# Attention scores by pairs of heads: one 128-row product per pair in place of two 64-row products, with block-diagonal latent queries

## The chip, the cores and the metric

The kernel runs as one program on the 8 NeuronCores of one Trainium2 chip. Each core owns 4 of the 32 sequences (256 tokens) and writes its own part of the output; there is no exchange between cores. A run's time is the device time of its slowest core, in microseconds, and a kernel's time is the median of its runs.

## What is computed

Two transformer layers on `x` (32 sequences of 64 tokens, 256 wide): a quantized cross attention and a ternary feed-forward, then a latent attention and a second feed-forward. The change is in the third of these four parts:

```python
# heads H = 16, HD = 128, latent KVC = 64, query latent QC = 96, rotated part R = 64
kv_c = kv @ W_kvc;  q_c = q @ W_dq
q_nope = (q_c @ W_uq).reshape(b, lq, H, HD);  q_rope = _rope((q_c @ W_qr).reshape(b, lq, H, R))
k_nope = (kv_c @ W_uk).reshape(b, lk, H, HD); k_rope = _rope(kv_c @ W_kr)
scores = (einsum(q_nope, k_nope) + einsum(q_rope, k_rope)) / sqrt(HD + R)   # per head, 64 queries x 64 keys
attn = softmax(where(good, scores, -1e30));  out = einsum(attn, v) @ W_o
```

Each sequence attends to its own 64 context tokens only. The kernel never forms `k_nope`: it folds `W_uq` and `W_uk` of each head into one 96 x 64 matrix (`wqk`), so that a head's unrotated scores are the product of a 64-wide latent query and the compressed keys `kv_c`.

## The kernel before

The program has four stages, each a block in which every engine has its own hand-written queue of instructions; between blocks all engines meet. The stages are `l0_keys_values`, `l0_attention`, `l0_project_ffn` (output projection and feed-forward of the first layer) and `l1_attention_ffn` (the last attention and feed-forward). A core's 256 tokens are NT = 2 tiles of 128 rows, and BO = 4 sequences ("batches", `b`) of S = 64. H1 = 16 heads are HP = 8 pairs.

**Operands of the scores.** `kvT` [128, 2, 256] holds the compressed keys block-wise: `kvT[0:64, 0]` and `kvT[64:128, 1]` are the same keys, the rest is zero. `L1Prepare.clear` zeroes it on GpSimd (L763) and `move_compressed` copies the two halves on ScalarE (L801) early in `l0_attention`, at n = 3 of 32 steps. `spread` makes the rotated keys `kT1` and the values `kv` from it, at the end of that stage.

**`l0_project_ffn` (L1090 on).** Four queues matter. GpSimd quantizes the groups of the last feed-forward's weights: `round_quotients(n)` (two instructions, L638 and L639) and `detour(n)` (three, L653 to L655), in the order rounding 0, rounding 1, detour 0, rounding 2, detour 1, rounding 3, detour 2, detour 3. ScalarE has `signs(n)` between them (L645, which needs rounding n; detour n needs it in turn), in a fixed order with its other work: `signs(0)`, a table load, `signs(1)`, the root for the norm (`clips`, L1156), two moves of folded query weights (L830), `round_rows(0)`, two moves of folded values, `move_rows(0)`, `signs(2)`, `round_rows(1)` (L1162), `move_rows(1)`, then the gated activations. TensorE turns tile t only after `round_rows(t)`. `fold_queries` (L824) multiplies the query and key weights of 16 heads: 96 stationary columns, 64 moving.

**The last stage, in order on TensorE.** (1) Query projections: for g = 0 to 3, four heads at a time, two products into banks `ps_q[0]` and `ps_q[1]` (rotated part, L1672) and one into `ps_q[2]` (latent part, L1676). VectorE multiplies each rotated part with the table `q_tab` into `qr` (L1545, eight instructions, semaphore `rope_ready`); ScalarE copies the latent part into `qn` (L1482, four instructions, `nope_ready`), with head pairs stacked: partitions 0 to 63 are the even head, 64 to 127 the odd one. (2) `score(b)` for b = 0 to 3: for each head h = 2p + r, two matmuls accumulate in rows 64r to 64r + 63 of the pair's block of `ps_s[b]`: the rotated part `qr[:, h]` with `kT1` (L1688), the latent part `qn[:, p]` with `kvT[:, r]` (L1689); the zero half of `kvT` removes the other head. The queries are the stationary operand, the 64 keys move. An fp32 matmul of this kind shows in the trace as two weight loads and two matmul records. (3) `turn_probs(0)`, a turn of weight group 4 (`turn_groups`, L664), `turn_probs(1)` (L1697), `weigh(0)`, `weigh(1)` (L1703), the first half of `project(0)` (L1708), `turn_probs(2)`, `turn_probs(3)`, the rest of `project(0)`, `weigh(2)`, `weigh(3)`, a turn of group 5, `project(1)`, and then the feed-forward.

**Beside it.** VectorE runs `shift(b)`: scale and mask (L1551), row maximum (L1553), for b = 0 and 3 also the subtraction (L1557), then `divide(b - 1)`: row sum (L1561), reciprocal (L1563), for b = 3 the division (L1568). GpSimd runs roundings 4 and 5 and detour 4, the subtraction of batches 1 and 2 (L1656), the division of batches 0 to 2 (L1663), and last detour 5. ScalarE: exponentials of batches 0 and 1, `move_probs(0)` (L1492), exponential 2, `move_probs(1)`, exponential 3, `move_out(0)`, `move_out(1)` (L1496), and so on. `flat` joins all free dimensions of a tile into one.

## Time and profile before

| | us |
|---|---|
| median of 3 runs | 273.77 (273.62 to 275.63) |
| the profiled execution | 274.68 |
| span of its slowest core (core 2) | 272.9 |
| spans of all cores | 268.7 to 272.9 |
| TensorE busy / weight loads | 199.7 (73%) / 136.9 (50%) |
| VectorE busy | 208.8 (77%) |
| ScalarE busy | 167.4 (61%) |
| GpSimd busy | 141.5 (52%) |
| last stage, from the first query projection to the end (core 2) | 215.6 to 272.9 |

A span runs from a core's first to its last instruction. PE is TensorE's matmuls, PEld its weight loads (they overlap), DVE VectorE, ACT ScalarE, POOL GpSimd. Busy shares are means over stages with different limits, so they don't say what bounds a stage; for that one follows, stage by stage, which instruction waited for which.

### The profile page before, as it was taken

What the parts mean: (1) busy time and instruction counts of PE and PEld (TensorE: products, weight loads), DVE (VectorE), ACT (ScalarE), POOL (GpSimd) and SP (SyncE); (2) the same over time, 40 slices, a digit from 0 to 9 for tenths busy, and PEclk for the clock granted to TensorE, in tenths of its full rate; (3) what the DMA queues carried; (4) which work ended last, traced back from release to release, by engine and by line L of the source; (5) the groups of instructions that cost most, each with busy time, mean ns of one, the idle gap of its engine ahead of it and who ended that gap; (6) DMA issues with size and microseconds to landing.
All of it is one profiled execution on the core that took longest, in us unless ns stands there. A gap on an engine that the chain in (4) does not pass through costs nothing. (4 is left out here: it accounts for less than half of the span.)

```text
span 272.9 us, 4690 instructions; the slowest of 8 cores (268.7 to 272.9 us)
## 1 busy us (share of the span) xinstructions
PE 199.7 (73%) x1780; PEld 136.9 (50%) x1801; DVE 208.8 (77%) x409; ACT 167.4 (61%) x201; POOL 141.5 (52%) x96
## 2 busy tenths in 40 slices
PE   0679999344659566956586668874676899899995
PEld 0556865141335344534353456721264789566474
DVE  0489498667998989998989998962986346955885
ACT  1031948726999888888988892766863253546310
POOL 4000000031258594998896576999996393790000
PEclk9999889959977979797977979997777799999999
DMA  4999602952899997799986000400000000000001
GB/s 87 168 220 327 219 1 37 297 147 79 196 313 286 274 247 241 228 292 191 220 277 194 4 0 7 112 0 0 2 0 0 4 0 2 2 0 2 0 0 38
DMA packets 12981, 32.18 MB, mean 118 GB/s; under 512 B 1792, under 2 KB 8000, under 8 KB 10816
## 3 DMA queue, kind: packets, MB, share of 16 engines
q1 hardware_dynamic: 10624, 30.32, 38.8%
q0 software_dynamic: 2336, 1.57, 4.9%
q8 instruction: 14, 0.23, 0.3%
q14 instruction: 7, 0.06, 0.1%
HBM read 33.07 MB, written 0.39 MB: 123 GB/s over the span
## 5 line engine op out<-in xcount | busy, mean ns | idle before, releaser
L1073 POOL TENSOR_SCALAR probsT<-words 128x2048 bf16<-128x2048 uint8 x31 | 58.6, 1898 | 29.2 <-DVE words L911 14.4
L1026 ACT ACTIVATE probs<-scores,exp_bias 128x2048 uint8<-128x2048 f32 x32 | 63.9, 1997 | 5.8 <-DVE exp_bias L1002 5.7
L996 DVE CUSTOM_DVE_ANT_0 scores<-ps_s,kstep_wide,top_scores 128x1024 f32<-128x1024 f32 x32 | 43.0, 1344 | 6.3 <-PE ps_s L937 3.7
L937 PE MATMUL ps_s<-kT,qT 128*128 128x512 bf16 x113 | 40.5, 437 | 5.8 <-DVE top_scores L996 3.4
L996 DVE CUSTOM_DVE_ANT_0 scores<-ps_s,kstep_wide,q_step 128x1024 f32<-128x1024 f32 x32 | 40.9, 1279 | 2.3 <-PE ps_s L937 1.2
L947 PE MATMUL ps_w<-ident,probs 128*128 128x128 bf16 x244 | 22.3, 244 | 26.9 <-ACT probs L1026 19.0
L947 PEld LDWEIGHTS ps_w<-ident,probs 128*128 128x128 bf16 x244 | 18.0, 111 | 40.6 <-ACT probs L1026 23.3
L351 PE MATMUL ps_k<-w_qkv,condT 128*128 128x256 f32 x64 | 18.5, 454 | 9.0 <-DMA condT<-in_condT 9.0
L913 ACT ACTIVATE words<-ps_w 128x1024 uint16<-128x1024 uint16 x20 | 20.3, 1017 | 7.4 <-PE ps_w L947 7.4
L961 PEld LDWEIGHTS ps_o<-v_int,probsT 128*128 128x128 bf16 x512 | 18.3, 100 | 10.9 <-issue 4.5
L351 PEld LDWEIGHTS ps_k<-w_qkv,condT 128*128 128x128 f32 x64 | 14.7, 233 | 12.3 <-issue 9.6
L961 PE MATMUL ps_o<-v_int,probsT 128*128 128x16 bf16 x512 | 18.0, 171 | 1.5 <-ACT kvT L801 1.5
L504 POOL TENSOR_SCALAR vT<-vT 128x2048 bf16<-128x2048 int8 x1 | 2.9, 2873 | 30.1 <-DVE vT L590 30.1
L638 POOL TENSOR_TENSOR g_hat<-g_w,g_inv 128x1024 bf16<-128x1024 bf16 x6 | 12.3, 2044 | 8.9 <-POOLq L1148 6.5
L378 PE MATMUL ps_v<-condT,w_qkv 128*128 128x512 f32 x32 | 15.4, 627 | 0.0
L654 POOL TENSOR_TENSOR g_hat<-g_hat,g_w 128x1024 bf16<-128x1024 bf16 x6 | 13.4, 2233 | 0.5
L655 POOL TENSOR_TENSOR g_w<-g_w,g_hat 128x1024 bf16<-128x1024 bf16 x6 | 13.4, 2230 | 0.5
L937 PEld LDWEIGHTS ps_s<-kT,qT 128*128 128x128 bf16 x128 | 9.6, 104 | 7.7 <-DVE top_scores L996 5.8
L653 POOL TENSOR_TENSOR g_hat<-g_hat,g_scale 128x1024 bf16<-128x1024 bf16 x6 | 12.3, 2054 | 0.1
L152 DVE BATCH_NORM_STATS2 stats_ln<-x 128x6 f32<-128x256 f32 x8 | 3.3, 425 | 10.1 <-DMA x<-in_x 9.9
L501 POOL TENSOR_SCALAR q_rows<-q 128x512 bf16<-128x512 int8 x1 | 0.6, 618 | 18.9 <-DVE q L517 18.9
L1545 DVE TENSOR_TENSOR a_qr<-ps_aq,q_tab 128x512 f32<-128x512 f32 x8 | 5.5, 692 | 5.5 <-PE ps_aq L1672 5.4
(272 smaller groups left out, 459.3 us busy)
## 6 DMA issues: line engine op xcount, KB each, us to landing
kstep_wide<-kstep_rows_dram SPq DMA_DIRECT2D x16, 1024.0 KB, 7.9
condT<-in_condT SPq DMA_DIRECT2D x4, 512.0 KB, 11.8
w_o<-in_W_oH SPq DMA_DIRECT2D x4, 512.0 KB, 9.5
w<-in_L_ffn_w1T SPq DMA_DIRECT2D x1, 1024.0 KB, 16.0
w<-in_L_ffn_w2T SPq DMA_DIRECT2D x1, 1024.0 KB, 16.2
w<-in_L_ffn_w3T SPq DMA_DIRECT2D x1, 1024.0 KB, 17.9
g_w<-in_L_ffn_w_gate_up POOLq DMA_DIRECT2D x1, 1024.0 KB, 24.2
uqT<-in_W_uqT SPq DMA_DIRECT2D x1, 768.0 KB, 8.8
```

The costliest lines, as they stand in the source:

```text
L351: last = pe.matmul(ps_k[:, i, :], condT[:, b, tok], w[:, b, D:2 * D], start=(b == 0), stop=(b == KB - 1))
L378: last = pe.matmul(ps_v[n % 2][:], w[:, b, 2 * D + c * P:2 * D + (c + 1) * P], condT[:, b, j * 512:(j + 1) * 512], start=(b == 0), stop=(b ...
L638: link(pool.tensor_tensor(k.g_hat[:, two], k.g_w[:, n], k.g_inv[:, n].unsqueeze(2).to_broadcast([P, NGR, GROUP]), ALU.mult))
L654: link(pool.tensor_tensor(hat, hat, w, ALU.subtract))
L655: pool.tensor_tensor(w, w, hat, ALU.add).then_inc(k.g_made, 1)
L913: eng.activation(to, source, ACT.Copy).then_inc(words_by_act, 1)
L937: last = pe.matmul(ps_s[m % SLOTS][:, j * 512:(j + 1) * 512], k.qT[:, t, h, :], k.kT[:, h // HEADS, cols], start=True, stop=True)
L947: last = pe.transpose(to, words_of[:, b * P:(b + 1) * P], k.ident16[:])
L961: last = pe.matmul(k.ps_o[:, n * HD0:(n + 1) * HD0], probsT[:, n % BUFS, b, r, :], k.v_int[:, b, r, h * HD0:(h + 1) * HD0], start=(b + r = ...
L996: vec.tensor_tensor_reduce(rows[:, n % NEGS, half], ps_s[m % SLOTS][:], k.kstep[:, h % STEPS, half], k.q_step[:, t, h:h + 1], -3e38 if c = ...
L1026: act.activation(probs[:, n % BUFS, :], rows[:, n % NEGS, :], ACT.Exp, bias=bias[:, n % BUFS:n % BUFS + 1], accum_out=k.expsum[:, n:n + 1] ...
L1073: pool.tensor_scalar(probsT[:, n % BUFS], flat(words[:, n % WORD_BUFS]).bitcast(U8).rearrange("p (b n r) -> p b r n", r=2, n=P), 1.0, 0.0, ...
```

## The change

The rotated queries `qr` are laid out by pair and batch ([P, HP, BO, 2, S]), so that two heads' 64 queries lie side by side and form one 128-wide stationary operand. The latent queries `qn` get the shape [P, HP, BO, 2, S] too, and are block-diagonal: the even head's queries on partitions 0 to 63 in columns 0 to 63 of each block of 128, the odd head's on partitions 64 to 127 in columns 64 to 127, zero elsewhere. The keys `kvT` lose their blocks and hold the same keys in both halves. `score(b)` then makes 2 matmuls a pair instead of 4. ScalarE copies each group's latent queries in two instructions of 64 partitions. The zeros of `qn` are written by two memsets at the head of GpSimd's queue in `l0_project_ffn`, each followed by a wait for itself; `qn` is therefore allocated before that stage. The memset of `kvT` goes away, and its copy becomes one instruction of 128 partitions.

```diff
-    k.kvT = k.sb_later("kvT", [P, 2, OWN])
+    k.kvT = k.sb_later("kvT", [P, OWN])
...
     def clear(self, pool):
         pool.memset(self.k.kv[:], 0.0).then_inc(self.cleared, 1)
-        pool.memset(self.k.kvT[:], 0.0).then_inc(self.cleared, 1)
...
     def move_compressed(self, act):
         act.wait_ge(self.kv_made, 1)
-        act.wait_ge(self.cleared, 2)
-        for r in range(2):
-            rows = slice(r * KVC, (r + 1) * KVC)
-            last = act.activation(k.kvT[rows, r, :], self.ps_c[rows], ACT.Copy)
-        last.then_inc(self.kvT_ready, 1)
+        act.activation(k.kvT[:], self.ps_c, ACT.Copy).then_inc(self.kvT_ready, 1)
 
     def move(self, act):
         act.wait_ge(self.kv_turned, 1)
+        act.wait_ge(self.cleared, 1)
...
         @block.gpsimd
         def _(pool):
+            for r in range(2):
+                pool.memset(k.qn[r * KVC:(r + 1) * KVC, :, :, 1 - r, :], 0.0).then_inc(qn_cleared, 1)
+                pool.wait_ge(qn_cleared, r + 1)
             round_quotients(k, pool, 0)
...
-    qr = k.sb("a_qr", [P, H1, OWN])
-    qn = k.sb("a_qn", [P, HP, OWN])
+    qr = k.sb("a_qr", [P, HP, BO, 2, S])
+    qn = k.qn
...
                 act.wait_ge(q_made, 3 * g + 3)
-                act.activation(qn[:, 2 * g:2 * (g + 1), :], ps_q[2][:], ACT.Copy).then_inc(nope_ready, 1)
+                for r in range(2):
+                    rows = slice(r * KVC, (r + 1) * KVC)
+                    last = act.activation(qn[rows, 2 * g:2 * (g + 1), :, r, :],
+                                          ps_q[2][rows].rearrange("p h (b s) -> p h b s", s=S), ACT.Copy)
+                last.then_inc(nope_ready, 1)
...
-                vec.tensor_tensor(qr[:, 2 * n:2 * n + 2, :].rearrange("p h (b s) -> p h b s", s=S), ps_q[n % 2][:].rearrange("p h (b s) -> p h b s", s=S),
+                vec.tensor_tensor(qr[:, n].rearrange("p b h s -> p h b s"), ps_q[n % 2][:].rearrange("p h (b s) -> p h b s", s=S),
                                   k.q_tab[:].unsqueeze(1).unsqueeze(1).to_broadcast([P, 2, BO, S]), ALU.mult).then_inc(rope_ready, 1)
...
             def score(b):
                 keys = slice(b * S, (b + 1) * S)
-                for h in range(H1):
-                    if b == 0 and h % 4 == 0:
-                        pe.wait_ge(rope_ready, h // 2 + 2)
-                        pe.wait_ge(nope_ready, h // 4 + 1)
-                    p, r = divmod(h, 2)
-                    to = ps_s[b][r * S:(r + 1) * S, p, :]
-                    pe.matmul(to, qr[:, h, keys], k.kT1[:, keys], start=True, stop=False)
-                    last = pe.matmul(to, qn[:, p, keys], k.kvT[:, r, keys], start=False, stop=True)
+                for p in range(HP):
+                    if b == 0:
+                        pe.wait_ge(rope_ready, p + 1)
+                        pe.wait_ge(nope_ready, p // 2 + 1)
+                    to = ps_s[b][:, p, :]
+                    pe.matmul(to, flat(qr[:, p, b]), k.kT1[:, keys], start=True, stop=False)
+                    last = pe.matmul(to, flat(qn[:, p, b]), k.kvT[:, keys], start=False, stop=True)
                 last.then_inc(scored, 1)
```

## Rows read from the trace of the kernel before

**Rows 1.** The list of cores: span, mean granted TensorE clock

```profile
core 1: 268.7 us, clock 0.907
...
core 2: 272.9 us, clock 0.896
```

**Rows 2.** The chain that ended last, core 2: start us, us, what

```profile
215.60 1.97 PE ps_aq L1672 x8
...
228.30 0.70 DVE a_sm L1551
```

**Rows 3.** The timeline, score loads: start us, us, engine, line, op, tiles, count, [idle]

```profile
226.13 0.20 PEld L1688 LDWEIGHTS ps_as<-kT,a_qr 128*64 128x64 f32 x4 [0.33 <-DVE a_qr L1545]
...
233.47 0.25 PEld L1689 LDWEIGHTS ps_aq<-kvT,a_qn 128*64 128x64 f32 x4
```

**Rows 4.** The timeline, VectorE's scaling of batch 0's and batch 3's scores

```profile
228.30 0.69 DVE L1551 SCALAR_TENSOR_TENSOR a_sm<-ps_as,mask 128x512 f32<-128x512 f32 x1 [2.23 <-PE ps_as L1689]
...
234.61 0.64 DVE L1551 SCALAR_TENSOR_TENSOR a_sm<-ps_aq,mask 128x512 f32<-128x512 f32 x1
```

**Rows 5.** The timeline of the stage before: GpSimd's and ScalarE's queues

```profile
168.85 1.90 POOL L638 TENSOR_TENSOR g_hat<-g_w,g_inv 128x1024 bf16<-128x1024 bf16 x1 [2.24 <-POOLq L928]
...
176.35 0.29 ACT L1156 ACTIVATE f_clip<-mv_ln,const 128x2 f32<-128x2 f32 x1 [0.36 <-DVEq L1245]
...
183.89 1.04 POOL L639 TENSOR_SCALAR g_q<-g_hat 128x1024 int8<-128x1024 bf16 x1
...
184.97 1.06 ACT L645 ACTIVATE g_hat<-g_q 128x1024 bf16<-128x1024 int8 x1 [3.32 <-POOL g_q L639]
```

**Rows 6.** The timeline: weight loads elsewhere; the second is core 1's

```profile
173.04 2.93 PEld L824 LDWEIGHTS ps_fh<-ukT,uqT 128*96 128x96 f32 x32
...
207.50 0.97 PEld L1405 LDWEIGHTS ps_fh<-w_dq,f_xcT 128*128 128x128 f32 x8 [0.75 <-ACT f_xcT L1224]
...
164.76 0.51 PEld L961 LDWEIGHTS ps_o<-v_int,probsT 128*128 128x128 bf16 x16
```

**Rows 7.** Windows; third column from the end: granted clock; second row: core 1's

```profile
173.20:175.80 2.60, 2.60 (x33) 2.55 (x31) 2.39 (x7) 2.15 (x3) 2.51 (x3) 1.00 0.26 104
...
207.40:208.80 1.40, 1.30 (x14) 1.30 (x15) 0.59 (x4) 0.05 (x1) 0.00 (x0) 1.00 0.00 0
...
226.00:230.00 4.00, 4.00 (x132) 3.87 (x133) 1.70 (x4) 1.88 (x2) 1.88 (x1) 1.00 0.01 4
```

**Rows 8.** The timeline behind the scores, all engines

```profile
237.62 1.04 POOL L1663 TENSOR_TENSOR a_probs<-a_ex,a_total 128x512 f32<-128x512 f32 x1 [1.62 <-DVE a_total L1563]
...
238.84 2.21 DVE L1568 TENSOR_TENSOR a_probs<-a_ex,a_total 128x512 f32<-128x512 f32 x1
...
239.20 1.99 PE L1708 MATMUL ps_as<-wvo,a_oT 128*128 128x256 f32 x8 [0.69 <-ACT a_oT L1496]
...
241.36 0.47 PEld L1697 LDWEIGHTS ps_aq<-ident,a_probs 128*128 128x128 f32 x4
...
243.12 2.12 POOL L655 TENSOR_TENSOR g_w<-g_w,g_hat 128x1024 bf16<-128x1024 bf16 x1
...
246.20 1.99 PE L1708 MATMUL ps_as<-wvo,a_oT 128*128 128x256 f32 x8 [0.20 <-ACT a_oT L1496]
```

**Rows 9.** Groups by form, GpSimd: line, op, shapes, count, busy us, mean ns, idle

```profile
L498 POOL MEMSET q_rows<- 128x2304 f32 x1 | 2.0, 2017 | 0.3 <-POOLq L199 0.3
...
L763 POOL MEMSET kvT<- 128x512 f32 x1 | 0.5, 515 | 0.0
...
L504 POOL TENSOR_SCALAR vT<-vT 128x2048 bf16<-128x2048 int8 x1 | 2.9, 2873 | 30.1 <-DVE vT L590 30.1
```

**Rows 10.** The timeline: a copy of latent queries, and TensorE on the same bank

```profile
221.06 0.60 ACT L1482 ACTIVATE a_qn<-ps_aq 128x512 f32<-128x512 f32 x1 [1.05 <-PE ps_aq L1676]
...
222.37 0.84 PEld L1676 LDWEIGHTS ps_aq<-qc,wqk 96*128 96x128 f32 x4
```

**Rows 11.** Waits, 80 to 160 us: in total, times, longest

```profile
ACT probs L1026 <- DVE exp_bias L1002: 3.1, 7, 0.7
```

More of the change, by code:

```diff
@@ L786, in spread @@
         for j in range(2):
-            last = pe.matmul(self.ps_k[:, j, :], self.w_kr[:, j, :], k.kvT[0:KVC, 0, :], start=True, stop=True)
+            last = pe.matmul(self.ps_k[:, j, :], self.w_kr[:, j, :], k.kvT[0:KVC, :], start=True, stop=True)
         last.then_inc(self.raw_made, 1)
@@ L790, in spread @@
             for r in range(2):
-                last = pe.matmul(self.ps_v[r * S:(r + 1) * S, b, :], k.kvT[0:KVC, 0, b * S:(b + 1) * S], k.ident[0:KVC, 0:KVC],
+                last = pe.matmul(self.ps_v[r * S:(r + 1) * S, b, :], k.kvT[0:KVC, b * S:(b + 1) * S], k.ident[0:KVC, 0:KVC],
                                  start=True, stop=True)
@@ L1143, in l0_project_ffn @@
               "h_turned hT_by_act hT_by_vec projected added")
-    centred, xc_turned, xcT_ready, qc_made, qc_scaled, qc_turned = k.sems("a0", "centred xc_turned xcT_ready qc_made qc_scaled qc_turned")
+    centred, xc_turned, xcT_ready, qc_made, qc_scaled, qc_turned, qn_cleared = k.sems(
+        "a0", "centred xc_turned xcT_ready qc_made qc_scaled qc_turned qn_cleared")
     gains_loaded, = k.sems("gains", "loaded")
@@ L1816, in build @@
     k.qc = k.sb_later("qc", [QC, OWN], scope=k.folding)
+    k.qn = k.sb_later("a_qn", [P, HP, BO, 2, S], scope=k.folding)
     l0_project_ffn(k)
```

## The prediction, made before the change was run

> **What bounds the kernel now.** I read the list of cores first: core 2 is the slowest, at 272.9 us, and core 1 the quickest, with 4.2 us between them [rows 1]. The profiled execution took 274.68 us, so 1.8 us lie around the slowest core's span. The chain that ended last comes next. It can be followed back only to 215.6 us, where the last stage opens; from there TensorE carries it through the query projections and the first batch's scores, and at 228.30 us it passes to VectorE's softmax work [rows 2]. So the scores of batch 0 are on the path; those of batches 1 to 3 are not yet.
>
> The timeline of TensorE in the score loop: the first weight load begins at 226.13 us, the last group of four at 233.47 us, and all 256 load and matmul pairs (4 batches, 32 matmuls each, two passes per fp32 matmul) lie between them [rows 3]. The last group ends at 233.72 us, less 0.14 for one load: 7.45 us over 255 steps, 29 ns a record, 1.87 us a batch. VectorE starts on batch 0 at 228.30 us, 0.30 us after those 1.87 us, and on batch 3 at 234.61 us, 2.1 us a batch [rows 4]. TensorE needs 1.87 us a batch, VectorE 2.1: VectorE paces this stretch, with little to spare.
>
> For the stage before, the chain says nothing, so I followed the waits of ScalarE. GpSimd opens that stage at 168.85 us and works without a hole through nine instructions (rounding of groups 0 and 1, the detour of group 0, rounding of group 2) to 184.93 us; ScalarE's third `signs` has idled 3.32 us for exactly this [rows 5]. Behind it in ScalarE's queue stands the rounding of token tile 1 (`round_rows(1)`), and on that the turning of tile 1 on TensorE, its gate and up products and all of the rest of the stage. GpSimd's chain of group quantization is thus the path here, though it has nothing to do with attention.
>
> **The score matmuls.** The change halves the number: 8 pairs, 2 matmuls, 2 passes make 32 records a batch in place of 64. But each stationary operand is now 128 queries wide instead of 64. The moving operand stays at 64 columns. What does such a record cost? The trace has no 128-wide fp32 load with 64 moving columns, but two near neighbours, both at full clock (1.00) as is the score loop [rows 6, 7]. `fold_queries` (L824) loads 96 wide and moves 64: 32 loads in 2.93 us, less 0.165 for one, over 31 steps is 89 ns. L1405 on core 1 loads 128 wide and moves 96: 8 loads in 0.97 us, less 0.19, over 7 steps is 111 ns. The wider load costs more than the 64-wide pair does, and the first row says it isn't the moving side: 64 moving columns there still take 89 ns. Today two half-width loads, which alternate between the lower and the upper half of the output, take 58 ns for both, so each half must be taking its own 58 ns beside the other. The change merges the halves and gives up this side-by-side work. I take 111 ns, the row whose load width is the same; scaled from L824 by width it would be 119 ns (1.0 us more over 128 records), and the lower end is 58 ns, if the moving 64 columns set the pace (below, rival A).
>
> The Trainium skill (TensorE: Matmul & The Clock Gate, LDWEIGHTS) has a load cost its column count over 1.2 per ns, 107 ns for 128 columns, whatever the rows. L824 and L1405 lie 4 to 9 ns above that; by the rule alone the 128 records would take 13.7 us instead of 14.2 and the sum would be 0.5 us lower.
>
> So a batch takes 32 x 0.111 = 3.55 us where it took 1.87, and TensorE, no longer VectorE, sets the pace. VectorE's starts become 226.13 + 0.30 + 3.55 per batch: 229.98, 233.53, 237.08, 240.63 us. The last was 234.61: 6.0 us late.
>
> **What is queued behind.** TensorE turns no probabilities before all scores are issued, now at 240.33 us. The turns of batch 0, weight group 4 and batch 1 (0.44 us each, as four loads of L1697 stand 0.11 us apart [rows 8]) follow at once, since those probabilities are long there. ScalarE's order then decides: its exponential of batch 3 stands ahead of the two moves of the weighed outputs. Batch 3's scores are scaled, reduced and shifted by 242.7 us, its exponential runs to 243.5 us, the two moves to 244.7, and the first output projection starts at 244.75 instead of 239.20 us: +5.55. The division of batch 2 on GpSimd starts 3.01 us after VectorE's last start, as before, so 6.0 us late, and with it the last group's three instructions and VectorE's division of batch 3, which beside them takes 2.21 us: about 247.1 us. TensorE wants it at 241.36 + 5.55 = 246.9: 0.2 more. GpSimd's last group was ready at 245.24 us and the projection of tile 1 waited for ScalarE to 246.20, so of its 6.0 us all but 0.1 goes into slack [rows 8]. Together 5.7 us on the end.
>
> **The clearing of the latent queries.** Two memsets are put ahead of GpSimd's first instruction in the stage before, each 64 partitions by 2048 elements, each waited for. Of the memsets in the trace, 2304 elements take 2.02 us and 512 take 0.515 [rows 9]. The line through them is 0.09 us plus 0.84 ns an element: 1.80 us for 2048. With the 0.08 us gaps of this queue, 2 x 1.88 = 3.75 us. The rows are whole-width and contiguous; the new ones are in runs of 64 elements on half the partitions. Below, half the price if half the partitions counted (1.9); above, the dearest GpSimd operation over 2048 elements, 2.87 us each (5.9) [rows 9]. I take 3.75, since the nearest rows are memsets. It has no cover: the queue is full to 184.93 us. ScalarE's square root of the norm (176.35 us) had 0.4 us of slack to its second `signs`, so tile 0 comes 3.4 us later, into the 3.32 us hole that itself moves by 3.75: free. Tile 1 and all behind it move by 3.75 us.
>
> **Small parts.** The latent queries are now copied in two 64-partition halves per group, at most 0.60 us more each. Group 1's copy starts at 221.06 us and would end at 222.25; TensorE's next use of that bank is at 222.37 [rows 10]: covered by 0.1 us. The last copy (226.24 us) now ends by 227.4, and pair 6, which waits for it, is reached at 228.8. The rotation's products are written in another order, same count: nothing. Early on, one memset (0.5 us on GpSimd) and one of two copies of 0.37 us on ScalarE go away; in the steady loop behind them ScalarE still waits for VectorE 7 times, 3.1 us [rows 11], so VectorE, whose work is untouched, absorbs it: 0, at best -0.4. TensorE idles 0.33 us ahead of its first score [rows 3]; if that goes, -0.3; if half of it does, -0.15, which I leave out.
>
> **Sum.** 5.7 + 3.75 = +9.4 us: 274.68 becomes 284.1 us; the median shown (273.77) is 0.9 us lower, so 283.2 us.
>
> **Rivals.**
> A, the moving columns set the pace: 58 ns a record, 1.86 us a batch, scores as before. Only the clearing is paid: +3.75, 277.5 us. For it: the count of columns times passes is unchanged. Against it: L824 at 89 ns with the same 64 moving columns. 7 in 100.
> B, the clearing lies off the path, because tile 0 or the folds are what the stage waits for: +5.7, 279.5 us. Against it: the 3.32 us idle row. 8 in 100.
> C, on the other side, not slower by 1%: a record costs a fixed issue time whatever its width, 29 ns today, so that half the records take half the time, 0.93 us a batch. VectorE's pace keeps the later batches, so the gain is the first batch's 0.94 and part of the 0.33 us hole, against 3.75: +2.6, 276.4 us. It decides from 29 ns a record downward. For it: bf16 loads of full width in L961 go 16 in 0.51 us, less 0.10 over 15 steps, 27 ns [rows 6]. Against it: L824 and L1405, the only fp32 rows, are three to four times that. 6 in 100.
> The Trainium skill (TensorE: Matmul & The Clock Gate, back-to-back issue gap) gives 1 to 64 moving columns one flat cost, its floor of about 25 ns, which would be case C; the same page keeps its fast weight load from FP32, which would explain why L961 is quick and L824 is not.
> D, dearer: memsets of 2.87 us (+2.1), or records at 119 ns (+1.0), or TensorE at the lower clock in more of the stage before, where core 2's 4.2 us against core 1 show how much phase can cost: 286.5 us or more. 9 in 100.
> My forecast, 280 to 286.5 us: 70 in 100.
>
> **How the numbers follow.** 283.2 us is the likeliest case. The range leaves out A and C (13 in 100) and the dear end of D (some 7), and takes in B at 279.5 us: 279.0 to 286.5 us. About 1% (2.7 us) is what a measurement of this kernel can tell from no change. C's 6 in 100 lie around that edge: within it 0.04, and 0.02 for faster, should the clearing be cheap as well; the rest, 0.94, is slower.
>
> **What would show it.** The score loads at 32 a batch, 111 ns apart, and VectorE's four starts 3.55 us apart; 89 or 58 ns between them would break the first term. GpSimd's two memsets of 1.8 us at the opening of the stage, and ScalarE's third `signs` 3.75 us later against that opening, with its idle still above 3 us; were that idle gone, B is right. The stretch from the stage's opening to TensorE's first query projection (168.85 to 215.60 us) grows by 3.75, from there to the end by 5.7. If the last stage grew less although the records cost 111 ns, the slack behind the scores is what I misjudged.

## The result and the profile after

The changed kernel takes 285.15 us (median of 4 runs, 283.11 to 286.61) against 274.55 us for the kernel before on the same chip (4 runs, 273.62 to 275.63). In some executions the cores of one die run at a lower granted clock and the time is longer, as in one of these four (285.47 us), so ratios here go by the undisturbed runs alone, whose median is 284.8 us. The ratio is 1.037, with a 95% interval of 1.029 to 1.045: some 10.2 us more. The forecast was 283.2 us, or +9.4 us on the profiled execution; the profiled executions are 274.68 and 284.84 us, +10.2 us.

First the list of cores of the changed kernel (span, mean granted clock), core 1 as in [rows 1] and the slowest, now core 5:

```profile
core 1: 277.5 us, clock 0.902
...
core 5: 283.0 us, clock 0.890
```

The chain of waits reaches back only into the last stage here too, so I cut each core's span at the two marks the prediction had named: GpSimd's first instruction of the stage before, and TensorE's first query projection. All numbers are differences of timeline rows and spans, in us.

| stretch | before, slowest core | after, slowest core | before, median core | after, median core |
|---|---|---|---|---|
| up to the stage's first GpSimd instruction | 168.85 | 169.97 | 168.5 | 167.6 |
| from there to the first query projection | 46.75 | 50.17 | 45.6 | 49.9 |
| from there to the end | 57.3 | 62.9 | 57.4 | 62.9 |
| of the last: first score load to first turn | 7.87 | 14.34 | | |

So the last stage grew by 5.6 us and the stage before by 3.4 us on the slowest cores, by 4.3 us on the median ones. The remaining 1.1 us of the slowest core lie ahead of both, where the median core got no slower: the core that happens to be last is another one.

**The score loop.** The timeline of TensorE's weight loads after, core 5, columns as in [rows 3]:

```profile
230.36 0.41 PEld L1691 LDWEIGHTS ps_as<-kT,a_qr 128*128 128x128 f32 x2
...
230.91 0.30 PEld L1691 LDWEIGHTS ps_as<-kT,a_qr 128*128 128x128 f32 x2
...
244.53 0.30 PEld L1692 LDWEIGHTS ps_aq<-kvT,a_qn 128*128 128x128 f32 x2
244.70 0.48 PEld L1700 LDWEIGHTS ps_ap<-ident,a_probs 128*128 128x128 f32 x4
```

There is no idle mark on the first row, where [rows 3] had 0.33 us: TensorE runs straight from the projections into the scores. The loop lasts 14.34 us, 112 ns for each of 128 records, against 29 ns for each of 256 before. VectorE's four scalings, to be held against [rows 4]:

```profile
234.29 0.69 DVE L1555 SCALAR_TENSOR_TENSOR a_sm<-ps_as,mask 128x512 f32<-128x512 f32 x1 [3.69 <-PE ps_as L1692]
...
237.87 0.69 DVE L1555 SCALAR_TENSOR_TENSOR a_sm<-ps_as,mask 128x512 f32<-128x512 f32 x1 [1.43 <-PE ps_as L1692]
...
241.44 0.69 DVE L1555 SCALAR_TENSOR_TENSOR a_sm<-ps_aq,mask 128x512 f32<-128x512 f32 x1 [1.33 <-PE ps_aq L1692]
...
245.01 0.69 DVE L1555 SCALAR_TENSOR_TENSOR a_sm<-ps_aq,mask 128x512 f32<-128x512 f32 x1 [1.33 <-PE ps_aq L1692]
```

They stand 3.57 us apart, and each but the first has idled 1.3 to 1.4 us for TensorE; the last row of [rows 4] had no idle at all. A window in the loop of core 5 (columns: window, its length, then busy us and instructions of PE, PEld, DVE, ACT and POOL, then granted clock, DMA share, GB/s) shows TensorE full at clock 1.00 with the others nearly empty:

```profile
235.00:240.00 5.00, 5.00 (x47) 5.00 (x47) 3.44 (x6) 0.63 (x1) 0.58 (x1) 1.00 0.02 3
```

**The stage before.** The timeline of core 5, GpSimd's and ScalarE's queues and the products they lead to, against [rows 5]:

```profile
169.97 3.65 POOL L1314 MEMSET a_qn<- 64x2048 f32 x2 [2.68 <-POOLq L924]
173.71 1.92 POOL L638 TENSOR_TENSOR g_hat<-g_w,g_inv 128x1024 bf16<-128x1024 bf16 x1
...
176.72 2.33 POOL L638 TENSOR_TENSOR g_hat<-g_w,g_inv 128x1024 bf16<-128x1024 bf16 x1
...
181.19 0.28 ACT L1153 ACTIVATE f_clip<-mv_ln,const 128x2 f32<-128x2 f32 x1
...
184.98 1.12 PE L1349 MATMUL ps_ft<-ident,f_q 128*128 128x128 f32 x4 [3.96 <-ACT f_q L1159]
...
190.07 1.06 ACT L645 ACTIVATE g_hat<-g_q 128x1024 bf16<-128x1024 int8 x1 [3.25 <-POOL g_q L639]
...
205.99 2.56 PE L1385 MATMUL ps_fh<-ident,f_hg 128*128 128x128 f32 x16 [1.93 <-DVE f_hg L1279]
...
212.08 2.12 POOL L655 TENSOR_TENSOR g_w<-g_w,g_hat 128x1024 bf16<-128x1024 bf16 x1
...
220.14 1.97 PE L1676 MATMUL ps_aq<-qc,wqr 96*128 96x256 f32 x8 [1.62 <-PEq L1145]
```

The two memsets take 3.65 us and the gap behind them 0.09: 3.74 us, where 3.75 was forecast. ScalarE's third `signs` (L645 at 190.07) comes 20.10 us after the stage's opening instead of 16.12, +3.98 us; the other 0.24 us are GpSimd's own instructions, which now overlap other VectorE work (the second L638 took 2.33 us). Its idle is 3.25 us, so the hole stayed. The last row of GpSimd's queue ends at 214.20, 44.2 us after the opening; before, it was 40.2.

The stage can be cut once more, where TensorE turns the hidden values of the feed-forward (L1385, whose line number is the same in both kernels). The row of the kernel before, core 2:

```profile
200.88 3.03 PE L1385 MATMUL ps_fh<-ident,f_hg 128*128 128x128 f32 x16 [1.91 <-DVE f_hg L1282]
```

It stands 32.0 us after the stage's opening, and 36.0 after the change: +4.0 us. That holds on each of the eight cores (32.0 to 32.1 before, 36.0 to 36.1 after). What differs from core to core lies behind this row: from it to the first query projection it is 12.3 to 14.7 us before (median 13.6) and 13.4 to 14.7 after (13.8). The slowest core before had 14.7 of them, at a mean granted clock of 0.65; the quickest, core 1, had 12.3 at 1.00.

**Behind the scores**, the rows that answer to [rows 8]:

```profile
248.06 1.04 POOL L1667 TENSOR_TENSOR a_probs<-a_ex,a_total 128x512 f32<-128x512 f32 x1 [3.09 <-DVE a_total L1567]
...
248.93 1.99 PE L1711 MATMUL ps_as<-wvo,a_oT 128*128 128x256 f32 x8 [0.69 <-ACT a_oT L1500]
...
249.21 2.30 DVE L1572 TENSOR_TENSOR a_probs<-a_ex,a_total 128x512 f32<-128x512 f32 x1 [0.44 <-POOL a_probs L1667]
...
251.56 0.42 PEld L1700 LDWEIGHTS ps_aq<-ident,a_probs 128*128 128x128 f32 x4 [0.44 <-DVE a_probs L1572]
...
256.35 1.99 PE L1711 MATMUL ps_as<-wvo,a_oT 128*128 128x256 f32 x8
```

Counted from each kernel's first projection (215.60 and 220.14), the first output projection came at 23.60 and now comes at 28.79 us: +5.19, the forecast 5.55 less the idle 0.33 ahead of the first score, which is gone. The turn of batch 3 waits 0.44 us for VectorE's division (0.2 was forecast), and the projection of tile 1 starts 5.6 us later on the same count.

### The profile page after: what moved, and what is told of

Its sections match the earlier page's. It is cut to its first block and busy times, and to the rows that moved or that the text cites. A ratio compares the mean times of both kernels' runs of the same rounds, so it can differ in the third digit from the quotient of the medians.

```text
span 283.0 us, 4464 instructions; the slowest of 8 cores (277.5 to 283.0 us)
## 1 busy us (share of the span) xinstructions
PE 208.5 (74%) x1673; PEld 141.7 (50%) x1673; DVE 207.6 (73%) x409; ACT 169.7 (60%) x204; POOL 144.8 (51%) x97
## 5 line engine op out<-in xcount | busy, mean ns | idle before, releaser
L933 PE MATMUL ps_s<-kT,qT 128*128 128x512 bf16 x128 | 46.1, 453 | 2.7 <-DVE top_scores L992 1.6
L351 PE MATMUL ps_k<-w_qkv,condT 128*128 128x256 f32 x64 | 16.1, 409 | 9.7 <-DMA condT<-in_condT 9.5
L351 PEld LDWEIGHTS ps_k<-w_qkv,condT 128*128 128x128 f32 x64 | 13.1, 207 | 12.3 <-issue 10.3
L638 POOL TENSOR_TENSOR g_hat<-g_w,g_inv 128x1024 bf16<-128x1024 bf16 x6 | 12.7, 2120 | 6.2 <-POOLq L1145 5.9
L378 PE MATMUL ps_v<-condT,w_qkv 128*128 128x512 f32 x32 | 14.5, 597 | 0.0
L655 POOL TENSOR_TENSOR g_w<-g_w,g_hat 128x1024 bf16<-128x1024 bf16 x6 | 13.1, 2175 | 0.5
L653 POOL TENSOR_TENSOR g_hat<-g_hat,g_scale 128x1024 bf16<-128x1024 bf16 x6 | 12.3, 2056 | 0.1
L645 ACT ACTIVATE g_hat<-g_q 128x1024 bf16<-128x1024 int8 x6 | 6.3, 1054 | 8.4 <-POOL g_q L639 8.4
```

The costliest lines, as they stand in the source:

```text
L351: last = pe.matmul(ps_k[:, i, :], condT[:, b, tok], w[:, b, D:2 * D], start=(b == 0), stop=(b == KB - 1))
L378: last = pe.matmul(ps_v[n % 2][:], w[:, b, 2 * D + c * P:2 * D + (c + 1) * P], condT[:, b, j * 512:(j + 1) * 512], start=(b == 0), stop=(b ...
L638: link(pool.tensor_tensor(k.g_hat[:, two], k.g_w[:, n], k.g_inv[:, n].unsqueeze(2).to_broadcast([P, NGR, GROUP]), ALU.mult))
L655: pool.tensor_tensor(w, w, hat, ALU.add).then_inc(k.g_made, 1)
L933: last = pe.matmul(ps_s[m % SLOTS][:, j * 512:(j + 1) * 512], k.qT[:, t, h, :], k.kT[:, h // HEADS, cols], start=True, stop=True)
```

## The experiments

Every kernel here was compared with the kernel before on its own chip (medians 275.14 us for the first four, 275.34 us for the next four, 276.01 us for the last).

### 1. The clearing alone, in the kernel before

```diff
@@ the stage before, GpSimd
+            for r in range(2):
+                pool.memset(k.qn[r * KVC:(r + 1) * KVC, :, :, 1 - r, :], 0.0).then_inc(qn_cleared, 1)
+                pool.wait_ge(qn_cleared, r + 1)
             round_quotients(k, pool, 0)
@@ the last attention
-    qn = k.sb("a_qn", [P, HP, OWN])
+    qn = flat(k.qn[:])[:, 0:HP * OWN].rearrange("p (h n) -> p h n", n=OWN)
```

> The kernel before with the two memsets alone, at the head of GpSimd's queue; scores as before. My theory (the quantization chain on GpSimd is the path of that stage): 3.65 us of memsets plus two gaps go straight to the end, +3.5 us (+1.3%), with TensorE's score records still 29 ns apart. Rival B (the chain is off the path, and the whole loss of the change, 10 us, is the scores'): no change, within 0.5 us.

Measured: 279.96 us, ratio 1.018 (1.010 to 1.027). The stage before is 49.4 to 50.6 us long on the eight cores (median 50.1, 45.6 before), the last stage 57.3 and the score loop 7.87 us as before. The timeline of its core 7:

```profile
170.49 3.65 POOL L1318 MEMSET a_qn<- 64x2048 f32 x2 [2.47 <-POOLq L928]
...
190.59 1.06 ACT L645 ACTIVATE g_hat<-g_q 128x1024 bf16<-128x1024 int8 x1 [3.61 <-POOL g_q L639]
```

The two memsets alone put the third `signs` 20.1 us behind the opening, as in the changed kernel, and cost 1.8% of the changed kernel's 3.7%. The stage grows by 4.5 us where 3.5 were expected. Rival B, the clearing off the path, falls.

### 2. The changed kernel with the clearing at the tail of GpSimd's queue

```diff
-            for r in range(2):
-                pool.memset(k.qn[r * KVC:(r + 1) * KVC, :, :, 1 - r, :], 0.0).then_inc(qn_cleared, 1)
-                pool.wait_ge(qn_cleared, r + 1)
             round_quotients(k, pool, 0)
...
                 detour(k, pool, n)
+            for r in range(2):
+                pool.memset(k.qn[r * KVC:(r + 1) * KVC, :, :, 1 - r, :], 0.0).then_inc(qn_cleared, 1)
+                pool.wait_ge(qn_cleared, r + 1)
```

> The changed kernel with the two memsets at the tail of GpSimd's queue of that stage, where the engine idled 5.9 us before the last stage. My theory: the clearing costs nothing there, and what is left against the kernel before is the scores' term, +5.6 us (+2.0%); against the changed kernel -3.5 us. Rival B: the place of the memsets doesn't matter, so it stays at about +10 us.

Measured: 281.03 us, ratio 1.020 (1.010 to 1.031). The stage before is back at 44.5 to 46.2 us; the last one is 62.9 us on six cores, as in the changed kernel (64.6 on the two others, whose query projections took 11.91 us instead of 10.22, at a granted clock of 0.86). GpSimd's queue on core 3:

```profile
211.30 3.65 POOL L1319 MEMSET a_qn<- 64x2048 f32 x2
...
215.98 1.90 POOL L638 TENSOR_TENSOR g_hat<-g_w,g_inv 128x1024 bf16<-128x1024 bf16 x1 [1.02 <-POOLq L1145]
```

The same 3.65 us of clearing cost nothing here: GpSimd still idles 1.0 us behind it. What is left is the price of the scores, and with experiment 1 (1.8% and 2.0%) it makes up the whole.

### 3. The changed kernel with the stationary operand cut in half again

```diff
-                    to = ps_s[b][:, p, :]
-                    pe.matmul(to, flat(qr[:, p, b]), k.kT1[:, keys], start=True, stop=False)
-                    last = pe.matmul(to, flat(qn[:, p, b]), k.kvT[:, keys], start=False, stop=True)
+                    for r in range(2):
+                        to = ps_s[b][r * S:(r + 1) * S, p, :]
+                        pe.matmul(to, qr[:, p, b, r], k.kT1[:, keys], start=True, stop=False)
+                        last = pe.matmul(to, qn[:, p, b, r], k.kvT[:, keys], start=False, stop=True)
```

> The changed kernel, layouts and memsets kept, but each pair's two matmuls cut back into four with 64 stationary columns, the two heads' halves in turn. My theory (the width of the load sets the pace, and two half-width loads run side by side): 64 records a batch, 29 ns apart, scores as long as before (1.87 us a batch), and the total is the clearing's alone, +3.5 us. Rival (the new layout, the strided queries or the zeros, slows the products): records slower than 29 ns and a total nearer +10 us.

Measured: 280.02 us, ratio 1.019 (1.012 to 1.026). The layout, the doubled keys and the clearing are those of the changed kernel, the stage before is as long as there (49.4 to 50.1 us), but the score loop takes 7.88 us again and the last stage 57.3. The loads of core 1:

```profile
232.00 0.20 PEld L1692 LDWEIGHTS ps_as<-kT,a_qr 128*64 128x64 f32 x4 [0.33 <-DVE a_qr L1549]
...
232.22 0.25 PEld L1692 LDWEIGHTS ps_as<-kT,a_qr 128*64 128x64 f32 x4
```

From the start of the first row to that of the second are eight records (four of L1692, four of L1693) in 0.22 us. So the whole 5.6 us of the last stage comes from merging the two halves into one wide load, and nothing of it from the new layout or the two-part copies on ScalarE; even the 0.33 us hole is back. Twice as many instructions with half the width take 7.88 us instead of 14.34.

### 4. The kernel before with the even heads first, then the odd ones

```diff
-                for h in range(H1):
-                    if b == 0 and h % 4 == 0:
-                        pe.wait_ge(rope_ready, h // 2 + 2)
-                        pe.wait_ge(nope_ready, h // 4 + 1)
-                    p, r = divmod(h, 2)
+                for i in range(H1):
+                    r, p = divmod(i, HP)
+                    h = 2 * p + r
+                    if b == 0 and i < HP and i % 2 == 0:
+                        pe.wait_ge(rope_ready, i + 2)
+                        pe.wait_ge(nope_ready, i // 2 + 1)
```

> The kernel before with only the order of the heads in a batch changed: the 8 even heads first (all in the lower half of the output), then the 8 odd ones. Same records, same work. My theory (today's 29 ns are two halves side by side, each 58 ns): neighbours now share a half, so 58 ns a record, 3.7 us a batch, and +5.9 us (+2.2%) in total. Rival C' (a record costs a fixed 29 ns issue time): no change at all.

Measured: 280.22 us, ratio 1.022 (1.011 to 1.034). Instructions, shapes and bytes are those of the kernel before; only the halves of the output no longer alternate. The loads of core 5, the first and the last row of the loop:

```profile
226.38 0.20 PEld L1689 LDWEIGHTS ps_as<-kT,a_qr 128*64 128x64 f32 x2
...
239.60 0.20 PEld L1689 LDWEIGHTS ps_aq<-kT,a_qr 128*64 128x64 f32 x2
```

The loop takes 13.82 us, 54 ns for each of 256 records; VectorE's scalings start 3.38 us apart; the last stage is 62.5 us long, 5.1 more (5.9 were expected for the total); the stage before is 44.3 to 45.6 us, unchanged. This is the side-by-side work that the prediction inferred, taken away by itself: a half-width record costs 54 ns when its neighbours share its half and 29 ns when the halves take turns. The rows show it as well: in [rows 3] and in experiment 3 four records of one line stand together (x4), those of two heads, and here only the two of one head (x2). The forecast 58 ns was a little high. The price at full clock rises with the columns loaded: 54 ns for 64, 89 for 96 [rows 6], 112 for 128. The Trainium skill (TensorE: Matmul & The Clock Gate, LDWEIGHTS) has the columns over 1.2 per ns, 53 and 107 ns for 64 and 128; the first agrees with 54, the second lies 5 ns under 112.

### 5. The changed kernel with 32 moving columns in place of 64

```diff
-                    to = ps_s[b][:, p, :]
-                    pe.matmul(to, flat(qr[:, p, b]), k.kT1[:, keys], start=True, stop=False)
-                    last = pe.matmul(to, flat(qn[:, p, b]), k.kvT[:, keys], start=False, stop=True)
+                    for j in range(2):
+                        some = slice(b * S + j * 32, b * S + (j + 1) * 32)
+                        to = ps_s[b][:, p, j * 32:(j + 1) * 32]
+                        pe.matmul(to, flat(qr[:, p, b]), k.kT1[:, some], start=True, stop=False)
+                        last = pe.matmul(to, flat(qn[:, p, b]), k.kvT[:, some], start=False, stop=True)
```

> The changed kernel with each product of a pair cut along the keys: two matmuls of 32 moving columns, each with the same 128-wide stationary operand, so 64 records a batch. My theory (a record costs its load, 111 ns, however few columns move): 7.1 us a batch, +14 us in the score loop against the changed kernel. Rival A (the moving columns set the pace): 3.55 us a batch as in the changed kernel, 56 ns a record, no change. Rival C (fixed cost): 111 ns too, but then the 29 ns of the kernel before would be unexplained.

Measured: 322.94 us, ratio 1.172 (1.162 to 1.181). Its loads, core 6:

```profile
229.22 0.30 PEld L1693 LDWEIGHTS ps_as<-kT,a_qr 128*128 128x128 f32 x2
...
231.00 0.30 PEld L1693 LDWEIGHTS ps_as<-kT,a_qr 128*128 128x128 f32 x2
...
278.99 0.55 PEld L1693 LDWEIGHTS ps_aq<-kT,a_qr 128*128 128x128 f32 x2
279.42 0.55 PEld L1694 LDWEIGHTS ps_aq<-kvT,a_qn 128*128 128x128 f32 x2
```

Between the first two rows are 16 records in 1.78 us, 111 ns each: with half the moving columns a record costs the same. Rival A, the moving columns, falls. But the loop took 51.0 us where 256 records at 111 ns would be 28.4, because at 232.9 us the granted clock fell, and the records then stand 213 ns apart. The windows of core 6, columns as above:

```profile
228.70:232.90 4.20, 4.20 (x38) 4.17 (x36) 0.21 (x1) 2.47 (x3) 2.01 (x1) 0.97 0.00 0
232.90:240.00 7.10, 7.10 (x35) 7.10 (x35) 0.79 (x2) 0.00 (x0) 0.00 (x0) 0.50 0.00 0
```

TensorE has no idle in either. Neither theory had foreseen the fall: +14 us was expected against the changed kernel, some +37 came. The price of a record could be read only from the 3.7 us ahead of it, and why the clock fell stays open.

### 6. The kernel before with ScalarE's signs later

If the chain through the third `signs` paces the stage, it can be loosened without the change: ScalarE rounds and moves token tile 1 first and does the two last `signs` behind.

```diff
             move_rows(0)
-            signs(k, act, 2)
             round_rows(1)
             move_rows(1)
+            signs(k, act, 2)
             silu(0)
...
-            signs(k, act, 3)
             act.wait_ge(inv_ready, NT + 1)
             act.activation(hg[:, 1], hg[:, 1], ACT.Identity, bias=const(k, ROUNDER), scale=hinv[:, 1:2]).then_inc(q_by_act, 1)
+            signs(k, act, 3)
```

> The kernel before with two lines moved in ScalarE's queue of the stage before: signs 2 behind round_rows(1) and move_rows(1), signs 3 behind the rounding of the hidden values of tile 1. Nothing else. My theory (that stage's path ran from GpSimd's rounding of group 2 through signs 2 into tile 1): the 3.32 us wait goes off the path; part comes back where GpSimd's later groups are wanted, -2 to -3 us (about -1%). Rival B: no change.

Measured: 273.33 us, ratio 0.987 (0.981 to 0.993). The stage is 42.2 to 45.1 us long (median 43.4, 2.2 less), the last one 57.3 (59.0 on one core). ScalarE and VectorE on core 5, whose stage opens at 167.96 us:

```profile
182.48 1.09 ACT L1162 ACTIVATE f_q<-f_xg,const,f_inv 128x256 f32<-128x256 f32 x2
...
185.60 1.05 ACT L645 ACTIVATE g_hat<-g_q 128x1024 bf16<-128x1024 int8 x1
...
188.70 2.68 DVE L1275 TENSOR_TENSOR f_hg<-f_h,gain 128x1024 f32<-128x1024 f32 x1
```

The third `signs` (185.60) starts with no idle ahead of it (0.2 us on six other cores), and the 3.32 us of [rows 5] no longer stand ahead of token tile 1. On six cores its rounding starts 12.7 us after the opening instead of 17.1, and TensorE turns the hidden values (L1385) after 29.7 us instead of 32.0. So that hole was on the path in the kernel before, but of the 4.4 us won only 2.3 come through. On the two other cores, of which core 5 is one, the rounding is 2.4 to 2.6 us earlier and the turn not at all (32.0): VectorE's multiplication L1275 takes 2.5 and 2.7 us there, against 1.8 in the kernel before. Experiment 7 shows what it meets. This kernel is quicker than both of the case.

### 7. The changed kernel with the same move

The edit is that of experiment 6, made in the changed kernel.

> The changed kernel, memsets at the head of GpSimd's queue, with the same two lines of ScalarE moved. My theory: tile 1 no longer waits for the third rounding, only tile 0 and the norm's root wait for signs 0 and 1, 3.4 us late by the memsets; so about -3 us against the changed kernel, +7 against before. Rival B: no change against the changed kernel.

Measured: 285.14 us, ratio 1.035 (1.030 to 1.040), no better than the changed kernel's 1.037. The gain of some 3 us that I expected is missing: the stage is 49.5 to 50.7 us long on five cores and 46.35 on three. Core 5, whose stage opens at 171.85 us:

```profile
186.85 1.11 PE L1349 MATMUL ps_ft<-ident,f_q 128*128 128x128 f32 x4 [3.96 <-ACT f_q L1159]
...
188.59 1.08 ACT L1159 ACTIVATE f_q<-f_xg,const,f_inv 128x256 f32<-128x256 f32 x2
188.75 3.39 PE L1362 MATMUL ps_fh<-tern,f_qT 128*128 128x512 bf16 x8 [0.78 <-ACT f_qT L1164]
...
191.97 0.60 PE L1349 MATMUL ps_o<-ident,f_q 128*128 128x128 f32 x4
```

The window around tile 0's product on the same core:

```profile
188.00:192.00 4.00, 3.25 (x9) 1.25 (x10) 0.00 (x0) 1.66 (x3) 3.83 (x4) 0.53 0.00 0
```

The move did what it should to ScalarE: tile 1 is rounded at 188.59, 16.7 us after the opening, where the changed kernel needed 21.1. TensorE had idled 3.96 us ahead of tile 0's turn (0.29 on core 2 of the kernel before), and the product behind it ran at a granted clock of 0.53. But that doesn't tell the five cores from the three. Core 3, one of the three, opens its stage at 167.52 us and has the same idle:

```profile
182.59 0.66 PE L1349 MATMUL ps_ft<-ident,f_q 128*128 128x128 f32 x4 [4.02 <-ACT f_q L1159]
```

Tile 1's gate and up products end 24.6 us after the opening on core 3 and 24.7 to 24.9 on cores 1, 5 and 7 of the five. The cores part just there, where VectorE multiplies tile 0's hidden values (L1272) beside GpSimd's `detour`. First core 7, whose stage opens at 165.84 us, then core 3:

```profile
190.05 2.12 POOL L655 TENSOR_TENSOR g_w<-g_w,g_hat 128x1024 bf16<-128x1024 bf16 x1
...
190.08 3.16 DVE L1272 TENSOR_TENSOR f_hg<-f_h,gain 128x1024 f32<-128x1024 f32 x1
...
191.67 1.22 DVE L1272 TENSOR_TENSOR f_hg<-f_h,gain 128x1024 f32<-128x1024 f32 x1
191.78 3.09 POOL L655 TENSOR_TENSOR g_w<-g_w,g_hat 128x1024 bf16<-128x1024 bf16 x1
```

On core 7 GpSimd is first, by 0.03 us: it takes its 2.12 us, and VectorE's instruction takes 3.16 and ends 1.08 us behind GpSimd's. On core 3 VectorE is first, by 0.11 us: it takes 1.22 us, and GpSimd's takes 3.09. The five cores with the long stage are exactly those where GpSimd was first (VectorE's instruction 2.7 to 3.2 us), the three others those where VectorE was (1.2). With VectorE's two later instructions of the kind, L1272 of tile 1 and L1279, it is 3.16 + 1.23 + 2.64 = 7.03 us on core 7 and 1.22 + 2.31 + 1.46 = 4.99 on core 3. TensorE turns the hidden values 35.9 to 36.0 us after the opening on the five cores, as in the changed kernel, and after 33.9 on the three. So the gain on ScalarE was lost to VectorE's waiting beside GpSimd, whose queue the memsets had moved by 4.0 us. That is read from the traces; no run moved GpSimd's instruction by itself.

The kernels of the case show the same meeting. Before the change, on core 2, L1275 takes 1.77 us from 190.49 us and ends 1.08 us behind GpSimd's L655; after it, on core 5, L1272 takes 1.77 from 195.60 and again ends 1.08 behind it.

On the three cores with the shorter stage another limit shows, the end of GpSimd's queue, here core 3:

```profile
211.88 0.62 PE L664 MATMUL ps_o<-ident,g_w 128*128 128x128 bf16 x8 [0.51 <-POOL g_w L655]
```

TensorE waits 0.51 us for GpSimd's last group. The memsets lengthen that queue by 4.0 us whatever ScalarE does. Of the 3.2 us that these cores are ahead at the stage's end, 1.7 are gone after the query projections, which take 11.91 us there instead of 10.22, at a granted clock of 0.86. So the clearing hits the stage at three places: through the third `signs`, through VectorE's instructions that meet GpSimd's, and through the tail of GpSimd's queue. Loosening the first alone brings up the others.

### 8. The kernel before with latent products on 64 rows

```diff
-                    last = pe.matmul(to, qn[:, p, keys], k.kvT[:, r, keys], start=False, stop=True)
+                    last = pe.matmul(to, qn[r * KVC:(r + 1) * KVC, p, keys], k.kvT[r * KVC:(r + 1) * KVC, r, keys], start=False, stop=True)
```

> The kernel before with the latent products cut to the 64 rows that hold their head: rows 64r to 64r + 63 of the latent queries and of the keys, where before all 128 rows were used and half of them met zeros. Same number of records, same columns. My theory (a load's time goes by its columns, not its rows): still 29 ns a record, no change within 0.5 us. A rival: products on a quarter of the array run beside one another, records under 25 ns, the scores done sooner; even then the end moves by less than 1 us, because VectorE paces that stretch.

Measured: 319.27 us, ratio 1.158 (1.151 to 1.166). Both expectations missed. The loads of core 6:

```profile
228.82 0.19 PEld L1689 LDWEIGHTS ps_as<-kvT,a_qn 64*64 64x64 f32 x2
...
231.39 0.19 PEld L1689 LDWEIGHTS ps_as<-kvT,a_qn 64*64 64x64 f32 x2
```

And the windows, columns as above, one ahead of the clock's fall and one behind it:

```profile
228.60:232.50 3.90, 3.90 (x32) 2.89 (x32) 0.00 (x0) 1.88 (x2) 1.70 (x1) 1.00 0.00 0
233.00:240.00 7.00, 7.00 (x36) 4.96 (x36) 1.05 (x2) 0.00 (x0) 0.00 (x0) 0.52 0.00 0
```

From 228.82 to 231.39 there are 20 records at clock 1.00, 128 ns each, with fewer rows of the array in use than before, where it was 29 ns. A record takes longer than its load alone (2.89 of 3.90 us are load), and the rows again show the two records of one head alone (x2): the products of two heads no longer run side by side. Then, with TensorE still busy throughout, the clock fell (0.52 in the second window) and a record takes some 200 ns. The zeros in the other 64 rows beside the latent keys, which look like waste in the kernel before, are what keeps its loop quick. Why the two heights don't overlap stays open; grouping the products by height wasn't tried.

### 9. Both causes undone in the changed kernel

The edits of experiments 2 and 3 together.

> The changed kernel with both suspected costs taken out and the rest of the change kept: memsets at the tail of GpSimd's queue, each pair's products cut back into 64-wide halves. Layouts, zeros in the queries, ScalarE's two copies a group and the one copy of the keys stay. My theory (two terms and no third): as fast as the kernel before, within 0.5%. Rival (something else of the change costs too, as the 0.8 us between my sum and the measured loss may say): +0.5 us or more, 1.002 to 1.01.

Measured: 275.22 us (12 runs) against 276.01 us (17 runs), ratio 1.001 (0.998 to 1.005). The stage before is 44.5 to 45.6 us, the last 57.3 (59.0 on one core), the score loop 7.89 us. Layout, doubled keys, two-part copies and the removed early instructions are all still in: together they are worth nothing that can be measured. By the times a third term of up to 0.5% (1.4 us) isn't excluded; the stages of the trace show none.

## Why the prediction was right, and which steps were not

**What bounds the kernel.** The scores of batch 0 and GpSimd's chain of group quantization were the two places that the change met, and experiments 1 and 2 lengthen exactly these, one each.

**The scores: +5.7 us forecast, +5.6 measured.** 111 ns a record was forecast from L1405 [rows 6], 112 came; VectorE's starts were put at 3.55 us and stand 3.57 apart. The reason given, two half-width loads working side by side, is shown by experiments 3 and 4. The 0.33 us of idle ahead of the first score [rows 3] vanished whole, which the prediction had left out, and against that the division of batch 3 cost 0.44 in place of 0.2.

**The clearing: +3.75 us forecast for the memsets, 3.74 measured, but the stage grew by more.** GpSimd's further instructions added 0.24, so that TensorE's turn of the hidden values comes 4.0 us later on every core. Behind that turn the median core takes 0.2 us more, 4.3 in all (4.5 in experiment 1). That the slowest cores show only 3.4 is luck: behind that turn the one before needed 14.7 us at a mean granted clock of 0.65, the one after 14.15 at 0.76.

**"Tile 0 comes 3.4 us later, into the 3.32 us hole: free."** It came 3.7 us later. Up to the turn of the hidden values it was free: that turn is 4.0 us later both on the four cores where TensorE idled 1.35 us ahead of tile 0 and on the four where it idled 3.96.

**"Tile 1 and all behind it": this step failed.** The prediction let the stage run from the third `signs` through tile 1's rounding, its turning and its gate and up products. In the kernel before, on core 2, those products end at 191.76 us and ScalarE's `silu` of them at 192.94, and VectorE comes to tile 1's hidden values only at 193.55, straight from its own work: tile 1's products had slack. What follows the third `signs` on the path is the first `silu` behind it in ScalarE's queue, then VectorE's queue, and there VectorE's multiplications, which last until 1.08 us behind the GpSimd instruction that they meet. This second way from GpSimd's queue to the end is what the prediction lacked. It did no harm to the sum, since both ways moved by 4.0 us, but for want of it the -3 us expected of experiment 7 didn't come.

**The small parts at nothing** held to within 0.5% (experiment 9), and with them the two-part copies.

**The remaining difference.** Forecast 283.2 against 285.15 us, 1.95 more. Of that, 0.8 is the median of before itself, 273.77 on three runs and 274.55 with a fourth. Another 0.75 is the sum: the profiled executions differ by 10.2 us where it said 9.4. On their slowest cores that is 3.4 in the stage before, 5.6 in the last, and 1.1 in the opening, for which the prediction had no term and in which the median core lost nothing. The last 0.4 is that the medians of all runs differ by 10.6.

**The rivals.** A (58 ns) falls by the 112 ns, and by experiment 5 for its reason. B falls by experiment 1. C (29 ns whatever the width) falls by the 112 ns. For few moving columns the Trainium skill (TensorE: Matmul & The Clock Gate, back-to-back issue gap) gives a flat floor of about 25 ns. The 54 to 112 ns here show that it isn't what binds an fp32 record with a load of its own. Of D, the dear memsets and the 119 ns didn't come: the memsets took 1.82 us each and the records 112 ns. Its third part came in kind, the mean granted clock of the stage before being 0.76 to 0.83 over the eight cores after the change and 0.82 to 0.89 before, but it cost the median core only the few tenths of a us behind the turn of the hidden values.

## What to carry to other kernels

For fp32 with few moving columns, count columns loaded, not matmuls: at full clock one record costs by its load's width (54 ns for 64, 112 ns for 128 columns), and two half-width products that alternate between the output's halves run side by side (29 ns each), so merging them into one full-width product halves the instructions and nearly doubles the time (7.87 to 14.34 us). The order of issue is part of that: the same products with the halves not alternating cost 2.2% of the kernel. And small set-up work on a seemingly idle engine costs its full time when it stands at the head of that engine's queue ahead of a chain others wait for, and nothing at the queue's tail; before moving work there, ask for the waits that end on that queue, for the instructions of other engines that grow when they meet it, and for the next longest path behind the one found.

## What the runs showed of the hardware that was not expected

- The granted clock can fall while TensorE is never idle. In experiment 5 it dropped to 0.50 (1.2 GHz) after the engine had been doing records of a 128-column load and 32 moving columns without a break, and stayed there through the 47 us that the loop still ran; in experiment 8 it fell as well, after records of 64 moving columns, 128 ns apart. In the changed kernel, with 64 moving columns and 112 ns a record, it stayed at 1.00. Later in experiment 5, with TensorE busy 5.31 of 6.00 us, so less than in the loop, but with other products, it is at 1.00 again:

```profile
284.00:290.00 6.00, 5.31 (x27) 4.01 (x26) 2.57 (x3) 3.19 (x5) 5.84 (x4) 1.00 0.00 0
```

  Of two loops in which TensorE is busy throughout, one thus kept the higher clock and the other lost it; what decides between them stays open. Cutting the moving operand in half, which left the price of a record at full clock as it was, took the kernel from 285.15 to 322.94 us.
- Products of 64 and of 128 rows in turn don't run side by side: 128 ns a record against 29 ns with all of them at 128 rows.
- An instruction of VectorE can take over twice its time beside one of GpSimd, and which of the two pays is a matter of which starts first. VectorE's multiplication of 1024 fp32 elements a partition took 1.22 us when it was ahead by 0.11 us, and 3.16 when GpSimd's was ahead by 0.03; GpSimd's took 3.09 and 2.12 us (experiment 7).
- A memset of GpSimd over 64 partitions in runs of 64 elements took 1.82 us for 2048 elements a partition, on the line of the full-width contiguous ones [rows 9] (1.80): half the partitions and the short runs together left no mark.
